# Channel mixing without GpSimd: a hidden tile's limit, square and high half in a row on ScalarE

## The edit

ScalarE now does relu, square and high part of a hidden tile one after the other (`hidden`); before, VectorE squared, and the high part of tile j-1 followed the relu of tile j. The low parts of the mixed input and the sums with x1 move from GpSimd to VectorE. Shifting, mixing and splitting of the next block's input are cut in two halves (v = 0 the rows for the up projection, v = 1 those for the gate) and spread over the tiles j. On TensorE the transposes move from j = 3 to j = 1, the gate matmuls from j = 1 to j = 2. On VectorE the gate products and sums of block i-1 (`results`) move from j = 1 to j = 2, and `rows` from j = 2 to j = 0.

```diff
--- before.py
+++ after.py
@@ -2197,10 +2197,10 @@
                             down(i, j - 2, first)
                         elif not first:
                             down(i - 1, NH + j - 2)
-                        if j == 1:
+                        if j == 1 and not last:
+                            transposes(i + 1)
+                        if j == 2:
                             gates(i, first)
-                        if j == 3 and not last:
-                            transposes(i + 1)
 
                 transposes(0)
                 body(0, first=True)
@@ -2219,19 +2219,19 @@
                     for kt in range(KT):
                         act.wait_ge(s_tr, KT * i + kt + 1)
                         act.activation(xc[:, kt, :, 1:1 + S], by_image(p_t[kt][:, :]), ACT.Identity, bias=vecs[:, kt, 3:4], scale=vecs[:, kt, 2:3]).then_inc(s_xc, 1)
+
+                def shifted(i, v):
                     act.wait_ge(s_xc, KT * (i + 1))
-                    for v in range(2):
-                        for kt in range(KT):
-                            act.activation(by_image(old[:, v, kt]), xc[:, kt, :, 0:S], ACT.Copy, scale=one_m[:, kt, v:v + 1]).then_inc(s_old, 1)
-
-                def high_parts(i, first=False):
-                    if not first:
+                    for kt in range(KT):
+                        act.activation(by_image(old[:, v, kt]), xc[:, kt, :, 0:S], ACT.Copy, scale=one_m[:, kt, v:v + 1]).then_inc(s_old, 1)
+
+                def high_parts(i, v, first=False):
+                    if v and not first:
                         act.wait_ge(s_r, 2 * i)
-                    for v in range(2):
-                        for kt in range(KT):
-                            act.wait_ge(s_mx, 2 * KT * i + KT * v + kt + 1)
-                            dst = xk_hi[:, kt, ds(i % 2, 1)] if v == 0 else xr_hi[:, kt:kt + 1]
-                            act.activation(dst, mixed[:, v, kt:kt + 1], ACT.Copy).then_inc(s_xh, 1)
+                    for kt in range(KT):
+                        act.wait_ge(s_mx, 2 * KT * i + KT * v + kt + 1)
+                        dst = xk_hi[:, kt, ds(i % 2, 1)] if v == 0 else xr_hi[:, kt:kt + 1]
+                        act.activation(dst, mixed[:, v, kt:kt + 1], ACT.Copy).then_inc(s_xh, 1)
 
                 def gates(i, first):
                     if not first:
@@ -2240,52 +2240,46 @@
                         act.wait_ge(s_r, 2 * i + n + 1)
                         act.activation(gate[:, 2 * n:2 * n + 2], p_r[:, 2 * n:2 * n + 2], ACT.Sigmoid).then_inc(s_g, 1)
 
-                def high(i, j, first=False):
-
+                def hidden(i, j, first):
+                    act.wait_ge(s_up, NH * i + j + 1)
+                    if j >= 2 or not first:
+                        act.wait_ge(s_sq, NH * i + j - 1)
+                    act.activation(pos[:, j % 2], p_u[j % 2][:, :], ACT.Relu).then_inc(s_po, 1)
+                    act.wait_ge(s_po, NH * i + j + 1)
+                    if j >= 2 or not first:
+                        act.wait_ge(s_hl, NH * i + j - 1)
+                    act.activation(sqr[:, j % 2], pos[:, j % 2], ACT.Square).then_inc(s_sq, 1)
                     act.wait_ge(s_sq, NH * i + j + 1)
                     if not first:
                         act.wait_ge(s_dn[j], i)
                     act.activation(hid_hi[:, j], sqr[:, j % 2], ACT.Copy).then_inc(s_hh, 1)
 
-                def body(i, first=False, second=False, last=False):
+                def body(i, first=False, last=False):
                     for j in range(NH):
-                        act.wait_ge(s_up, NH * i + j + 1)
-                        if j >= 2 or not first:
-                            act.wait_ge(s_sq, NH * i + j - 1)
-                        act.activation(pos[:, j % 2], p_u[j % 2][:, :], ACT.Relu).then_inc(s_po, 1)
-                        if j:
-                            high(i, j - 1, first)
-                        elif not first:
-                            high(i - 1, NH - 1, second)
-                        if j == 3:
+                        hidden(i, j, first)
+                        if j == 4:
                             gates(i, first)
                         if not last:
-                            if j == 4:
+                            if j == 2:
                                 rows(i + 1)
+                            if j == 3:
+                                shifted(i + 1, 0)
                             if j == 5:
-                                high_parts(i + 1)
+                                shifted(i + 1, 1)
+                            if j == 6:
+                                high_parts(i + 1, 0)
+                            if j == 7:
+                                high_parts(i + 1, 1)
 
                 rows(0, first=True)
-                high_parts(0, first=True)
+                for v in range(2):
+                    shifted(0, v)
+                for v in range(2):
+                    high_parts(0, v, first=True)
                 body(0, first=True)
-                body(1, second=True)
-                with act.Fori(2, NB - 1, 1) as i:
+                with act.Fori(1, NB - 1, 1) as i:
                     body(i)
                 body(NB - 1, last=True)
-                high(NB - 1, NH - 1)
-
-            @block.gpsimd
-            def _(pool):
-                with pool.Fori(0, NB, 1) as i:
-                    for v in range(2):
-                        for kt in range(KT):
-                            pool.wait_ge(s_xh, 2 * KT * i + KT * v + kt + 1)
-                            hi = xk_hi[:, kt, ds(i % 2, 1)] if v == 0 else xr_hi[:, kt:kt + 1]
-                            dst = xk_lo[:, kt, ds(i % 2, 1)] if v == 0 else xr_lo[:, kt:kt + 1]
-                            pool.tensor_tensor(dst, mixed[:, v, kt:kt + 1], hi.bitcast(F32), ALU.subtract).then_inc(s_xl, 1)
-                    for t in range(BT):
-                        tile = ds(BT * i + t, 1)
-                        pool.tensor_tensor(chip.h[:, tile], chip.h[:, tile], x1[:, tile], ALU.add).then_inc(s_hx, 1)
 
             @block.vector
             def _(dve):
@@ -2298,18 +2292,29 @@
                         tile = ds(BT * i + t, 1)
                         dve.tensor_scalar(xn[:, t:t + 1], x1[:, tile], mv1[:, tile, 0], rstd[:, tile], ALU.subtract, ALU.mult).then_inc(s_xn, 1)
 
-                def mixes(i, first=False):
-                    if not first:
-                        dve.wait_ge(s_xl, 2 * KT * i)
-                    for v in range(2):
-                        for kt in range(KT):
-                            dve.wait_ge(s_old, 2 * KT * i + KT * v + kt + 1)
-                            dve.scalar_tensor_tensor(out=by_image(mixed[:, v, kt]), in0=xc[:, kt, :, 1:1 + S], scalar=vecs[:, kt, v:v + 1],
-                                                     in1=by_image(old[:, v, kt]), op0=ALU.mult, op1=ALU.add).then_inc(s_mx, 1)
+                def mixes(i, v, first=False):
+                    if not first:
+                        dve.wait_ge(s_xl, 2 * KT * (i - 1) + KT * (v + 1))
+                    for kt in range(KT):
+                        dve.wait_ge(s_old, 2 * KT * i + KT * v + kt + 1)
+                        dve.scalar_tensor_tensor(out=by_image(mixed[:, v, kt]), in0=xc[:, kt, :, 1:1 + S], scalar=vecs[:, kt, v:v + 1],
+                                                 in1=by_image(old[:, v, kt]), op0=ALU.mult, op1=ALU.add).then_inc(s_mx, 1)
+
+                def low_parts(i, v):
+                    for kt in range(KT):
+                        dve.wait_ge(s_xh, 2 * KT * i + KT * v + kt + 1)
+                        hi = xk_hi[:, kt, ds(i % 2, 1)] if v == 0 else xr_hi[:, kt:kt + 1]
+                        dst = xk_lo[:, kt, ds(i % 2, 1)] if v == 0 else xr_lo[:, kt:kt + 1]
+                        dve.tensor_tensor(dst, mixed[:, v, kt:kt + 1], hi.bitcast(F32), ALU.subtract).then_inc(s_xl, 1)
 
                 def low(i, j):
                     dve.wait_ge(s_hh, NH * i + j + 1)
                     dve.tensor_tensor(hid_lo[:, j], sqr[:, j % 2], hid_hi[:, j].bitcast(F32), ALU.subtract).then_inc(s_hl, 1)
+
+                def add_x1(i):
+                    for t in range(BT):
+                        tile = ds(BT * i + t, 1)
+                        dve.tensor_tensor(chip.h[:, tile], chip.h[:, tile], x1[:, tile], ALU.add).then_inc(s_hx, 1)
 
                 def results(i):
                     dve.wait_ge(s_g, 2 * (i + 1))
@@ -2328,30 +2333,32 @@
 
                 def body(i, first=False, last=False):
                     for j in range(NH):
-                        dve.wait_ge(s_po, NH * i + j + 1)
-                        if j >= 2 or not first:
-                            dve.wait_ge(s_hl, NH * i + j - 1)
-                        dve.tensor_tensor(sqr[:, j % 2], pos[:, j % 2], pos[:, j % 2], ALU.mult).then_inc(s_sq, 1)
-                        if j:
-                            low(i, j - 1)
-                        elif not first:
```

(23 more changed lines are left out.)

## What the kernel has to compute

```python
xc = _ln(x, ln2_g, ln2_b)
xx2 = _shift(xc)
xk2 = xc * cm_k + xx2 * (1 - cm_k)
xr2 = xc * cm_r + xx2 * (1 - cm_r)
kk = jnp.square(jax.nn.relu(jnp.einsum('btc,hc->bth', xk2, ffn_Wk)))
kv = jnp.einsum('bth,ch->btc', kk, ffn_Wv)
rkv = jax.nn.sigmoid(jnp.einsum('btc,oc->bto', xr2, ffn_Wr)) * kv
return x + rkv
```

## The kernel as it stood

| | |
|---|---|
| time, median of three runs | 2212.11 us |
| the profiled execution's own time | 2205.89 us |
| its span | 2204.1 us |
| channel loop, first up matmul to last statistics | 1737.7 to 1982.3 us |
| TensorE busy, 1738 to 1992 us | 218.69 of 254 us |
| VectorE busy there | 174.21 us |
| ScalarE busy there | 122.47 us |
| GpSimd busy there | 77.71 us |
| granted TensorE clock, 1856 to 1860 us | 1.00 |
| granted TensorE clock, 1852 to 1856 us | 0.58 |

### Its profile

The page is one execution under the profiler, slowest core; times in us unless marked ns, Lnnn a source line. Parts: engine busy times, 40 slices in busy tenths (PEclk is TensorE's granted clock), DMA queues, the critical chain, the costliest instruction groups (busy, mean ns, idle before and its releaser), DMA issues. The chain is left out here.

```text
span 2204.1 us, 31009 instructions
## 1 busy us (share of the span) xinstructions
PE 1624.6 (74%) x9824; PEld 1399.2 (63%) x9824; DVE 1593.7 (72%) x3110; ACT 991.7 (45%) x1701; POOL 575.1 (26%) x427
## 2 busy tenths in 40 slices
PE   0036666362669986999999999919997499984876
PEld 0035555352558776999999999904554487773665
DVE  8957999753458774677777777747998477766787
ACT  0017676122234442444444444417885444543554
POOL 0204344202720001233333333210000133312553
PEclk9987777555789997999999999959998799996999
DMA  4230000012677878443635243330000100001001
GB/s 135 100 103 1 0 0 0 30 51 81 125 193 267 248 270 329 112 120 70 210 72 143 44 140 99 81 105 0 0 0 0 43 1 0 0 0 40 20 19 39
DMA packets 102256, 181.52 MB, mean 82 GB/s; under 512 B 27184, under 2 KB 81200, under 8 KB 97536
## 3 DMA queue, kind: packets, MB, share of 16 engines
q1 hardware_dynamic: 85120, 159.59, 22.0%
q0 software_dynamic: 17024, 20.53, 5.4%
HBM read 267.31 MB, written 70.14 MB: 153 GB/s over the span
## 5 line engine op out<-in xcount | busy, mean ns | idle before, releaser
L110 PE MATMUL p_r<-xs_hi,w_r 128*128 128x256 f32 x1248 | 355.6, 285 | 1.4 <-DVE xs_lo L1605 1.4
L112 PE MATMUL p_r<-xs_hi,w_r 128*128 128x256 f32 x1248 | 352.1, 282 | 0.0
L111 PE MATMUL p_r<-xs_lo,w_r 128*128 128x256 f32 x1248 | 352.0, 282 | 0.0
L110 PEld LDWEIGHTS p_r<-xs_hi,w_r 128*128 128x128 f32 x1248 | 236.1, 189 | 1.8 <-DVE xs_lo L1605 1.8
L111 PEld LDWEIGHTS p_r<-xs_lo,w_r 128*128 128x128 f32 x1248 | 236.2, 189 | 0.0
L112 PEld LDWEIGHTS p_r<-xs_hi,w_r 128*128 128x128 f32 x1248 | 236.0, 189 | 0.0
L1483 POOL DMA_INDIRECT h_acc<-y_out,slot_token x78 | 127.1, 1630 | 357.4 <-ACT y_out L1567 291.0
L1579 ACT ACTIVATE lin_r<-p_r,b 128x256 f32<-128x256 f32 x312 | 130.2, 468 | 149.7 <-issue 131.1
L1834 PE MATMUL p_j<-xa,wm_f 128*128 128x512 f32 (+1 forms) x384 | 170.1, 601 | 0.9 <-ACT gate L1918 0.9
L110 PE MATMUL p_s<-x_hi,w_hi_s 128*128 (+1 forms) x256 | 108.4, 423 | 71.1 <-PEq L1237 43.2
L1632 DVE SCALAR_TENSOR_TENSOR g_r<-p_r,b,lin_r 128x256 f32<-128x256 f32 x156 | 68.3, 480 | 107.9 <-ACT lin_r L1579 107.9
(11 more groups left out here) (392 smaller groups left out, 5083.6 us busy)
## 6 DMA issues: line engine op xcount, KB each, us to landing
w_r<-w_split SPq DMA_DIRECT2D x78, 2048.0 KB
w_r<-w_split SPq DMA_DIRECT2D x39, 1024.0 KB
w_split<-chunk SPq DMA_DIRECT2D x32, 1024.0 KB, 6.0
chunk<-in_w SPq DMA_DIRECT2D x32, 512.0 KB, 3.8
w_split<-chunk SPq DMA_DIRECT2D x32, 256.0 KB, 6.3
b<-in_b_out SPq DMA_DIRECT2D x39, 128.0 KB, 2.0
h<-in_x SPq DMA_DIRECT2D x4, 1024.0 KB, 5.9
h_rows<-h SPq DMA_DIRECT2D x4, 1024.0 KB, 3.9
```

Of the source, the lines that this page charges most:

```text
L110: pe.matmul(out, w_hi, m_hi, start=(first and k == 0), stop=False)
L111: pe.matmul(out, w_hi, m_lo, start=False, stop=False)
L112: mm = pe.matmul(out, w_lo, m_hi, start=False, stop=(last and k == n - 1))
```

## Expected

The prediction took TensorE to bound the channel loop. To 2212 us it added 30 us for new waits net of removed ones and 9 us for half clock: 2251 us, range 2235 to 2272.

## On the chip

The edit cost 2.7% of the run time.

The changed kernel takes 2269.39 us (median of four runs, 2268.17 to 2270.06) against 2212.01 us (2211.72 to 2213.23): 57.4 us more, ratio 1.0267 with a 95% interval of 1.0253 to 1.028. Its profiled execution took 2268.17 us, with a span of 2266.2 us. Of the 62 us between the two profiled spans, 6 lie ahead of this stage (block 0's normalized rows, `xn`, start at 1733.72 us and not at 1727.58), where the code is the same.

The account below looks back on a forecast made before the run.

Parts of the forecast that it names:

- What bounds the loop: Channel loop: TensorE bounds it; a block needs 26.1 us and takes 30.16 us, with 4.1 us of waits between.
- The gate products behind tile 2's low part: Before each block's first down projection: TensorE idle 4.1 us, because VectorE frees p_y only after tile 2's low rows.
- The low input rows behind tile 7's low part: At the block's end: the next block's first up projection waits 3.3 us for its low input rows.
- The normalized rows for the transposes: Early in each block: rows ready 5.1 us after the first up projection, wanted at 4.0, a 1.1 us wait.
- What is removed: Hidden tiles in each block: the 4.1 us of TensorE waits for low rows, made late by VectorE sharing with GpSimd, go.
- waits of 30 us: Seven block transitions at 4.5 us more per block: +31 us, less 1 us for the first low parts.
- five of fourteen: Gaps of 3 to 4 us on TensorE: half clock follows five of fourteen, for which 9 us are allowed.
- a block at full clock: TensorE's work in one block of the channel loop, with eight tiles, gate matmuls and transposes: 26.1 us.
- the price of a half-clock stretch: TensorE behind a gap: one stretch at half clock costs about 1.9 us, as in the kernel before.
- The forecast's rival: Gate-product and normalized-row waits hidden by queued TensorE work; 3.3 us left per block, about 2206 us; faster given 0.05.

## Looking back

### Why the prediction came true, and which term was too small

The main cause of the 57 us is the order of VectorE's program: work that TensorE waits for stands behind the low part of a hidden tile whose up projection TensorE has only just done. With two pieces of that work (the products with the gate, and the low input rows for the next block) placed a tile earlier and nothing else touched, the changed kernel took 2208.64 us instead of 2269.39, where the kernel before took 2213.9 in the same series; that is all of the loss and 5 us more.

**What bounds the loop.** The forecast said that TensorE bounds the channel loop and that only waits on its path count. That holds: in the changed kernel VectorE was busy for 137 and ScalarE for 166 of the loop's 300.5 us, and with the two pieces placed earlier the same work on the same engines took 236.8 us.

**The gate products behind tile 2's low part.** The products with the gate free the buffer that the next block's first down projection writes, and the forecast gave TensorE a wait of 4.1 us for them in each of seven blocks. The trace has seven of 4.15 us, 29.1 us in all. With these products alone one tile earlier the changed kernel took 2232.29 us, 37 us less. With them one tile later in the kernel before, and nothing else changed, that kernel took 2254.73 us against 2213.9, 41 us more. It is the largest part.

**The low input rows behind tile 7's low part.** For these rows, which the next block's first up projection needs, the forecast gave 3.3 us at each of seven block boundaries. The trace has 3.2 us at six of them and 4.63 at the first, 23.8 us in all. With these rows alone made at tile 6 the changed kernel took 2244.61 us, 25 us less.

**The normalized rows for the transposes.** They stand behind tile 0's low part and two low input parts, and the forecast gave 1.1 us a block. It was 1.12 us in three blocks and 3.58 us in block 0, and it did not appear in three, where half-clock matmuls ahead of it filled the time. The total is 6.9 us against the forecast's 7.7, so here the sum came nearer than its parts: one block was 2.5 us over and three had no wait.

**What is removed.** The forecast had the waits for the hidden tiles' low parts go, 20.6 us in the kernel before, and they are gone. VectorE's low part, which took 921 ns on average in the kernel with GpSimd at work, takes 692 ns without it. Before the change a square on VectorE took 0.69 us in the median and up to 1.59 us. The Trainium skill, page "SBUF — State Buffer", section "SBUF: two separate sides", says that a VectorE instruction with two SBUF inputs and a GpSimd instruction that reads SBUF take a shared pair of ports from each other as an exclusive lock; the trace agrees: in the kernel before, 21 low parts that overlapped GpSimd's work by 0.67 us or more took 1.2 to 1.8 us, seven that overlapped by 0.44 us and 36 that did not overlap took 0.68 to 0.69 us, and with GpSimd empty all 64 took 0.68 to 0.70 us. The gain is small: with the two pieces placed earlier TensorE's idle time in the loop is 19.4 us against 25.6 before the change, and the kernel is 5 us faster. How much of that comes from GpSimd's absence and how much from moving the square to ScalarE was not separated.

**The term that failed is the clock.** The forecast added waits of 30 us and 9 us for half clock, "for five of fourteen" gaps: 2251 us. The measured time was inside the range, but 18 us above that number. After the first tiles TensorE lost 20.3 us at half clock, not 9, because ten of the fourteen gaps brought it and not five: each of the seven gaps of 4.15 us, and three of the seven at the boundaries. A stretch cost 1.7 us of TensorE time; behind three of the 4.15 us gaps and the boundary gap of 4.63 us it lasted twice as long, from within the gap, and cost 2.5 us. Two smaller errors point the same way: in the first 17 us of the loop half clock took 4.4 us against 2.5 before, and a block at full clock is not 26.1 us of TensorE work but 26.6 (28.12 us in the kernel with both pieces placed earlier, less 1.56 us of waits), which is 3 us over seven blocks. 11.3 + 1.9 + 3 = 16 of the 18 us; the rest is open.

The forecast took the price of a half-clock stretch from the kernel before (1.9 us; a single stretch measures 1.7 in both kernels), and that was sound. For its five of fourteen it gave no reason. In the kernel before 2 of 12 gaps brought a stretch, but they were at most 1.76 us long, and they say little about gaps of 4 us. The forecast's rival, in which the waits for the gate products and the normalized rows stay hidden behind work that TensorE has queued, did not happen for the gate products: TensorE stood idle in all seven blocks. For the normalized rows the wait was hidden in three blocks, about 1 us each, but by matmuls at half clock.

### What to carry to other kernels

In a program of fixed order, place each piece of work by the last thing that the instruction ahead of it waits for. VectorE was busy for less than half of the loop and still held TensorE up for 60 us, because short work that was ready stood behind a low part that wasn't. When a forecast opens gaps on TensorE longer than any in the stage's old trace, the old share of slow stretches says little about them, so price a half-clock stretch behind each. Here that would have given 14 x 1.7 = 24 us, where 20.3 were lost. Of the loop's 56 us, 39 are added idle time and 17 longer busy time.

### What the runs showed of the clock

The granted clock behind TensorE's longer gaps in this loop, behind the loop's first up projection, by the length of the gap. A fall counts when it comes in the gap or at most 1.5 us after its end:

| gap | in | clock fell |
|---|---|---|
| 1.55 to 1.76 us | the kernel before | 2 of 12 |
| 1.55 to 1.76 us | the kernel before with gate products late | 2 of 12 |
| 1.78 and 1.79 us | the kernel with both pieces earlier; the one with low rows earlier | 2 of 2 |
| 2.68 us | the three kernels with a piece or both earlier, one each | 3 of 3 |
| 3.2 us | the changed kernel; the one with gate products earlier | 5 of 12 |
| 3.43 us | the kernel before with gate products late | 7 of 7 |
| 3.58 us | the changed kernel | 1 of 1 |
| 4.15 us | the changed kernel; the one with low rows earlier | 14 of 14 |
| 4.63 us | the changed kernel; the one with gate products earlier | 2 of 2 |

The length alone does not decide it: gaps of the same length differ in what follows them, and all five of 1.8 and 2.7 us brought a fall where seven of 3.2 us did not. What decides it was not settled here. One single stretch cost 1.7 us of TensorE time behind gaps of 3.2 and of 4.15 us alike. The granted clock had only the two levels, 1.2 and 2.4 GHz, in stretches without a switch in them, as the Trainium skill, page "TensorE: Matmul & The Clock Gate", section "What's actually happening", says. Matmuls of 512 columns started 0.43 us apart at half clock and 0.23 us apart at full clock (median 232 ns). For full clock the same page, section "Wait — 56ns, not 53.3ns?", has 215.7 ns; the distance measured in this kernel is 8% longer, and the measured one is what the sums here use.
